# Attention and feed-forward layer: early x tiles, weight casts in short records from the eighth tile on, feed-forward groups inside the last attention steps

## The edit

Eight x tiles get buffers of their own, in the place that fcA takes later; four are asked for at once, and b_out after the eighth. The casts of the feed-forward weights wait until eight tiles are normalised; fcA holds the first half of W_fc's columns instead of the first half of its rows. All casts are cut into rows of 1024 or 2048 elements, in the order partition, block, column. Sixteen of the first super-tile's fc groups are put into steps 28 to 32 of attention and behind it; in steps 29 to 32 the scores are made one step earlier. ScalarE takes over the evacuation of the first four transposed tiles.

```diff
+FILL = {28: 2, 29: 4, 30: 3, 31: 3, 32: 3}
+EARLY = range(29, NA)
...
+        now += [("fc", 0, fc + k) for k in range(FILL.get(i, 0))]
+        fc += FILL.get(i, 0)
...
-    last = [("o", NT - 1, nh) for nh in range(2)]
+    last = [("fc", 0, fc)] + [("o", NT - 1, nh) for nh in range(2)]
+    rest = [("fc", 0, n) for n in range(fc + 1, 32)] + [("fc", s, n) for s in range(1, NS) for n in range(32)]
...
+    sb("xs", [128, 8 * C], F32, 66560)
...
+    PIECES = (range(18, 27), range(16, 18), range(0, 16), range(27, 32))
...
+    def x_tile(t):
+        return A["xs"][:, C * t: C * t + C] if t < 8 else A["xt"][:, C * ((t - 8) % 3): C * ((t - 8) % 3) + C]
...
# TensorE
+        scores(0)
         for i in range(NA):
-            scores(i)
             for g in BEFORE[i]:
                 dense(g)
             turn_weights(i)
+            if i + 1 in EARLY:
+                scores(i + 1)
             for g in AFTER[i]:
                 dense(g)
             if i + 8 < NT:
                 turn_xn_tile(i + 8)
             attend(i)
+            if i + 1 < NA and i + 1 not in EARLY:
+                scores(i + 1)
...
# sync queue
-        for t in range(3):
+        for t in range(4):
             load_x(t)
-        E.dma_start(A["bo"][:], bout_d).then_inc(d_c, 16)
-        for t in range(NT):
+        for t in range(1, NT):
+            if t == 5:
+                E.dma_start(A["bo"][:], bout_d).then_inc(d_bo, 16)
             if t + 3 < NT:
                 E.wait_ge(v_xn, t + 1)
                 load_x(t + 3)
...
# GpSimd queue, behind w_qkv and w_out
-        for kc in range(4):
-            E.dma_start(A["fcA"][:, FF * kc: FF * (kc + 1)], wfcT_d[128 * kc: 128 * (kc + 1), :]).then_inc(d_fa, 16)
-
-        for kc in range(4):
-            E.dma_start(wfc_sc[128 * kc: 128 * (kc + 1), :],
-                        wfcT_d[512 + 128 * kc: 512 + 128 * (kc + 1), :]).then_inc(d_cast, 16)
+        fc_src = wfcT_d.rearrange("(k p) c -> p k c", p=128)
+        fc_sc = wfc_sc.rearrange("(k p) c -> p k c", p=128)
+        pr_src = wprojT_d.rearrange("(f p) c -> p f c", p=128)
+        pr_sc = wpr_sc.rearrange("(f p) c -> p f c", p=128)
...
+        E.wait_ge(v_xn, 8)
+        for b in range(4):
+            E.dma_start(fcA[:, 2 * b: 2 * b + 2, :], fc_src[:, 2 * b: 2 * b + 2, 0: FF // 2]).then_inc(d_fa, 16)
+
         for b in range(8):
-            E.dma_start(wpr_sc[512 * b: 512 * (b + 1), :],
-                        wprojT_d[512 * b: 512 * (b + 1), :]).then_inc(d_cast, 16)
-        E.wait_ge(d_cast, 16 * 12)
...
+            k0, c0 = 2 * (b // 2), 1024 * (b % 2)
+            E.dma_start(fc_sc[:, k0: k0 + 2, c0: c0 + 1024],
+                        fc_src[:, k0: k0 + 2, FF // 2 + c0: FF // 2 + c0 + 1024]).then_inc(d_cf, 16)
+        for b in range(16):
+            E.dma_start(pr_sc[:, 2 * b: 2 * b + 2, :], pr_src[:, 2 * b: 2 * b + 2, :]).then_inc(d_cp, 16)
```

More of the change, by code:

```diff
@@ L77, in dup_width @@
     return 128 - 16 * s
+FILL = {28: 2, 29: 4, 30: 3, 31: 3, 32: 3}
+EARLY = range(29, NA)
 def dense_order():
     first = [("qk", 0, h) for h in range(16)] + [("v", i, nh) for i in range(4) for nh in range(2)]
-    before, after = [], []
+    before, after, fc = [], [], 0
     for i in range(NA):
@@ L89, in dense_order @@
             now += [("qk", s + 1, 4 * j + h) for h in range(4)]
+        now += [("fc", 0, fc + k) for k in range(FILL.get(i, 0))]
+        fc += FILL.get(i, 0)
         before.append(now)
         after.append([("o", i - 2, nh) for nh in range(2)] if i >= 2 else [])
-    last = [("o", NT - 1, nh) for nh in range(2)]
-    return first, before, after, last
-FIRST, BEFORE, AFTER, LAST = dense_order()
-DENSE = FIRST + [g for i in range(NA) for g in BEFORE[i] + AFTER[i]] + LAST
+    last = [("fc", 0, fc)] + [("o", NT - 1, nh) for nh in range(2)]
+    rest = [("fc", 0, n) for n in range(fc + 1, 32)] + [("fc", s, n) for s in range(1, NS) for n in range(32)]
+    return first, before, after, last, rest
+FIRST, BEFORE, AFTER, LAST, REST = dense_order()
+DENSE = FIRST + [g for i in range(NA) for g in BEFORE[i] + AFTER[i]] + LAST + REST
 DENSE_AT = {g: n for n, g in enumerate(DENSE)}
@@ L104 @@
     COUNT.append((_e, _done[_e]))
-ACT_DENSE, DVE_DENSE = _done["act"], _done["dve"]
 def done_with(g):
@@ L138, in build_program @@
     st_sc = nc.dram_tensor("st_sc", [L, C], BF16, kind="Internal").ap()
-    wfc_sc = nc.dram_tensor("wfc_sc", [C // 2, FF], BF16, kind="Internal").ap()
+    wfc_sc = nc.dram_tensor("wfc_sc", [C, FF // 2], BF16, kind="Internal").ap()
     wpr_sc = nc.dram_tensor("wpr_sc", [FF, C], BF16, kind="Internal").ap()
@@ L182, in build_program @@
     sb("fcB", [128, 4 * FF], BF16, 1024)
-    sb("prA", [128, 16 * C], BF16, 33792)
+    sb("hsb", [128, 32 * 512], BF16, 33792)
     sb("xnc", [128, 2 * 4096], BF16, 99328)
-    sb("hsb", [128, 32 * 512], BF16, 115712)
+    sb("prA", [128, 16 * C], BF16, 115712)
     sb("prB", [128, 16 * C], BF16, 148480)
@@ L208, in sem @@
         return stack.enter_context(nc.semaphore("s_" + name))
-    d_c, d_wo, d_xs, d_fa, d_fb, d_cast = (sem("d_" + n) for n in ("c", "wo", "xs", "fa", "fb", "cast"))
+    d_c, d_bo, d_wo, d_xs, d_fa, d_fb, d_cf, d_cp = (
+        sem("d_" + n) for n in ("c", "bo", "wo", "xs", "fa", "fb", "cf", "cp"))
+    d_x0 = [sem("d_x0%d" % n) for n in range(8)]
     d_w = [sem("d_w%d" % n) for n in range(6)]
@@ L214, in build_program @@
     d_st = [sem("d_st%d" % n) for n in range(2)]
-    d_p = [sem("d_p%d" % n) for n in range(3)]
+    d_p = [sem("d_p%d" % n) for n in range(4)]
     d_xn = [sem("d_xn%d" % n) for n in range(2)]
@@ L219, in build_program, with x_landed @@
     d_o = [sem("d_o%d" % n) for n in range(3)]
-    p_d, p_s, p_t, p_o, p_h, p_y = (sem("p_" + n) for n in ("d", "s", "t", "o", "h", "y"))
-    a_d, a_e, a_ln, a_rs, a_pt, a_ot, a_rl, a_g = (
-        sem("a_" + n) for n in ("d", "e", "ln", "rs", "pt", "ot", "rl", "g"))
+    p_d, p_s, p_t, p_o, p_y = (sem("p_" + n) for n in ("d", "s", "t", "o", "y"))
+    a_d, a_e, a_ln, a_rs, a_pt, a_ot, a_g = (
+        sem("a_" + n) for n in ("d", "e", "ln", "rs", "pt", "ot", "g"))
     v_me, v_d, v_va, v_xn, v_xt, v_sm, v_cd, v_pw, v_dup, v_h, v_ac, v_ot = (
         sem("v_" + n) for n in ("me", "d", "va", "xn", "xt", "sm", "cd", "pw", "dup", "h", "ac", "ot"))
-    FC_FIRST = list(range(0, 8)) + list(range(16, 32)) + list(range(8, 16))
+    PIECES = (range(18, 27), range(16, 18), range(0, 16), range(27, 32))
+    FC_FIRST = [fc for piece in PIECES for fc in piece]
     def fc_order(s):
         return FC_FIRST if s == 0 else list(range(32))
+    def x_tile(t):
+        return A["xs"][:, C * t: C * t + C] if t < 8 else A["xt"][:, C * ((t - 8) % 3): C * ((t - 8) % 3) + C]
+    def x_landed(t):
+        return (d_x0[t], 16) if t < 8 else (d_x[(t - 8) % 3], 16 * ((t - 8) // 3 + 1))
     def tensor_engine(E):
@@ L262, in dense @@
                                   start=(kc == 0), stop=(kc == 7))
+                elif kind == "fc":
+                    if kc == 0 and part == 0:
+                        E.wait_ge(d_xn[w % 2], 16 * (w // 2 + 1))
+                    if kc == 0 and w == 0 and part in (0, 16):
+                        E.wait_ge(d_fa if part == 0 else d_fb, 64)
+                    w0 = 2048 * kc + 128 * (part % 16)
+                    x0 = 4096 * (w % 2) + 512 * kc
+                    mm = E.matmul(bank[:], A["fcA" if part < 16 else "fcB"][:, w0: w0 + 128],
+                                  A["xnc"][:, x0: x0 + 512], start=(kc == 0), stop=(kc == 7))
                 else:
@@ L321, in attend @@
             mm.then_inc(p_o, 1)
-        E.wait_ge(d_c, 48)
+        E.wait_ge(d_c, 32)
         for t in range(4):
@@ L327, in tensor_engine @@
             dense(g)
-            if n in (3, 7, 11, 15):
-                turn_xn_tile(4 + n // 4)
+            if n in (4, 7, 10, 13):
+                turn_xn_tile(4 + (n - 4) // 3)
+        scores(0)
         for i in range(NA):
-            scores(i)
             for g in BEFORE[i]:
@@ L339, in tensor_engine @@
             attend(i)
+            if i + 1 < NA and i + 1 not in EARLY:
+                scores(i + 1)
         for g in LAST:
             dense(g)
-        E.wait_ge(v_d, DVE_DENSE)
         for s in range(NS):
[L346 to L360, removed]
+            for g in REST:
+                if g[1] == s:
+                    dense(g)
             for tt in range(4):
@@ L368, in tensor_engine @@
                             E.wait_ge(v_h, 32 * s + (fc + 1 if s > 0 else max(fc_order(0)[:k + 1]) + 1))
-                        if m == 0 and fc in (0, 16, 8):
-                            E.wait_ge(d_p[{0: 0, 16: 1, 8: 2}[fc]], 16)
+                        if m == 0:
+                            for n, piece in enumerate(PIECES):
+                                if fc == piece[0]:
+                                    E.wait_ge(d_p[n], 16)
                         h0 = 512 * fc + 128 * tt
@@ L386, in evacuate @@
```

(136 more changed lines are left out.)

## The program it belongs to

```python
xn = layernorm(x)                       # x: (8, 4096, 1024) f32
# attention in windows of 4 rows, stride 2, 8 heads of 128
qkv = xn @ w_qkv                        # (1024, 3072)
win = qkv[:, idx]                       # idx: starts 0, 2, 4, ...; 4 rows each
attn = softmax(q @ k.T / 32)            # per window and head
y = (attn @ v) @ w_out + b_out
s = zeros.at[:, idx].add(y)             # windows overlap
# feed-forward part
h = square(relu(xn @ W_fc.T))           # (4096, 4096)
y = h @ W_proj.T                        # (4096, 1024)
g = silu(mean of 5 threshold steps(y))  # spikes, each step a compare and an add
out = x + s * g
```

## Where the time went without the edit

| what | value |
|---|---|
| time, median of 3 runs | 1613.58 us (1613.34 to 1735.4) |
| span of the profiled execution, slowest core | 1614.1 us (cores 1608.7 to 1614.1) |
| TensorE busy, VectorE, ScalarE | 1424.0, 649.9, 389.4 us |
| TensorE busy, and granted clock, 125 to 231 us | 2.62 us, 0.53 |
| DMA engines busy, 125 to 231 us | 0.97 |
| TensorE busy, and granted clock, 245 to 450 us | 203.71 us, 1.00 |
| TensorE busy, and granted clock, 650 to 850 us | 173.07 us, 0.92 |
| longest wait of TensorE, for q and k evacuated by ScalarE | 106.7 us, one wait |

### One profiled run, no edit

How to read it: one execution, slowest core, us unless ns; L and a number is a source line. 1 busy time by engine, 2 the same in 40 slices (tenths; PEclk the granted TensorE clock), 3 DMA queues, 4 the chain that set the end, 5 groups by cost and what they waited for, 6 DMA issues and landing times.

```text
span 1614.1 us, 20382 instructions; the slowest of 8 cores (1608.7 to 1614.1 us)
## 1 busy us (share of the span) xinstructions
PE 1424.0 (88%) x7274; PEld 674.7 (42%) x7274; DVE 649.9 (40%) x1172; ACT 389.4 (24%) x654; POOL 19.6 (1%) x34
## 2 busy tenths in 40 slices
PE   1991019999999999669999999999999999999997
PEld 0440005555545554334444444444444444444443
DVE  2330005454545442332452542633624525426335
ACT  0330003333333333213113022031131230220310
POOL 3000000000000000000000000000000000000000
PEclk9996559999999999789999999999999999999998
DMA  9999972122122020534130220210311302201102
GB/s 186 202 173 111 112 105 72 53 73 79 47 79 72 15 98 14 176 92 131 29 119 10 71 86 1 92 65 1 124 34 49 109 1 86 72 1 66 66 1 92
DMA packets 44144, 123.57 MB, mean 77 GB/s; under 512 B 3472, under 2 KB 17936, under 8 KB 41616
## 3 DMA queue, kind: packets, MB, share of 16 engines
q1 hardware_dynamic: 32944, 84.54, 15.7%
q0 software_dynamic: 11104, 37.75, 15.0%
HBM read 113.89 MB, written 46.14 MB: 99 GB/s over the span
## 4 chain that ended last, share of the span: by engine, by line
PE 87%; another core or an unknown queue 7%; DVE 3%; DMA 2%; issue 1%; ACT 1%; SPq 0%; DVEq 0%; ACTq 0%
PE pD L358 27%; PE pO L373 14%; PE pS L373 14%; PE pD L252 14%; PE pD L270 8%; PE pD L261 7%; PE pT L308 1%; DMA xt<-x 1%; PE pS L297 1%; PE pS L294 1%; DMA bo<-b_out 1%; PE pO L319 1%; PE pT L282 1%; DVE cc L517 0%
## 5 line engine op out<-in xcount | busy, mean ns | idle before, releaser
L252 PE MATMUL pD<-xnT,wq 128*128 128x512 bf16 x1024 | 230.7, 384 | 113.7 <-ACT kr L392 106.7
L358 PE MATMUL pD<-xnc,fcA 128*128 128x512 bf16 x1024 | 262.8, 379 | 1.2 <-DVE stt L566 1.2
L358 PE MATMUL pD<-xnc,fcB 128*128 128x512 bf16 x1024 | 262.8, 379 | 0.0
L462 ACT ACTIVATE hrl<-pD 128x512 bf16<-128x512 f32 x256 | 152.8, 597 | 353.2 <-PE pD L358 346.7
L598 DVE TENSOR_TENSOR hsb<-hrl 128x512 bf16<-128x512 bf16 x256 | 107.8, 424 | 303.4 <-ACT hrl L462 294.7
L252 PEld LDWEIGHTS pD<-xnT,wq 128*128 128x128 bf16 x1024 | 100.8, 99 | 237.1 <-issue 119.9
L358 PEld LDWEIGHTS pD<-xnc,fcA 128*128 128x128 bf16 x1024 | 100.1, 98 | 122.3 <-issue 1.7
L358 PEld LDWEIGHTS pD<-xnc,fcB 128*128 128x128 bf16 x1024 | 100.2, 98 | 120.8
L270 PE MATMUL pD<-wo,oT 128*128 128x512 bf16 x512 | 126.3, 404 | 1.3 <-ACT oT L423 1.3
L566 DVE SCALAR_TENSOR_TENSOR stt<-bo,pD 128x512 bf16<-128x512 f32 x60 | 41.3, 688 | 196.2 <-PE pD L270 196.2
L261 PE MATMUL pD<-wq,xnT 128*128 128x512 bf16 x528 | 118.8, 379 | 0.1
(11 more groups left out here) (58 smaller groups left out, 888.9 us busy)
## 6 DMA issues: line engine op xcount, KB each, us to landing
xt<-x SPq DMA_DIRECT2D x32, 512.0 KB, 3.8
xi<-x SPq DMA_DIRECT2D x32, 512.0 KB, 4.8
out<-xi SPq DMA_DIRECT2D x32, 512.0 KB, 3.0
wpr_sc<-w_projT POOLq DMA_DIRECT2D x8, 1024.0 KB, 182.6
xn_sc<-xnT SPq DMA_DIRECT2D x8, 1024.0 KB, 5.0
st_sc<-stt SPq DMA_DIRECT2D x32, 256.0 KB, 2.1
xnc<-xn_sc SPq DMA_DIRECT2D x8, 1024.0 KB, 8.2
sti<-st_sc SPq DMA_DIRECT2D x32, 256.0 KB, 4.8
```

Source lines behind the costliest of these rows:

```text
L252: mm = E.matmul(bank[:], A["wq"][:, base: base + 128], xnT[:, kc, c0: c0 + 512], start=(kc == 0), stop=(kc == 7))
L358: mm = E.matmul(pD[n % 3][:], A["fcA" if kc < 4 else "fcB"][:, w0: w0 + 128], A["xnc"][:, x0: x0 + 512], start=(kc == 0), stop=(kc == 7))
L462: E.activation(A["hrl"][:, h0: h0 + 512], pD[n % 3][:], AF.Relu).then_inc(a_rl, 1)
```

## On the chip

Change in run time: -8.5%.

The changed kernel took 1476.28 us (median) against 1613.46 us for the kernel before in the same comparison: ratio 0.9151, 95% interval 0.9136 to 0.9167, 137 us less. One execution of each kernel was in a slower state (1735.4 and 1742.87 us), and the ratio is of the others.

The account below looks back on a forecast made before the run. TensorE was taken to be starved three times: at the start, in a 107 us wait for an x tile, and by softmax chains ending attention. 1613.6 - 15 - 105 - 38 = 1455 us, range 1432 to 1498.

Parts of the forecast that it names:

- mechanism for the hole: Before the scores of step 3: x tile queued behind xnT's store, whose 1 KB records each wait for a cast packet; 137 us.
- term for the end of attention: 646.4 to 719.3 us, softmax waits: sixteen fc groups (28 us of work) move in, 73 becomes 60; 38 us saved.
- the front: Kernel start: x0 to x3 asked for at once, without b_out; TensorE starts near 25 instead of 43.8; 15 us saved.
- the hole of 107 us: TensorE's wait before the scores of step 3, ended by an x tile's statistics; predicted to shrink to 0 to 15 us.
- The packet size: Software queue's casts: 752 packets left for 12.6 MB, some 17 KB and 2.1 us each.
- The hole's term, 105 us: Wait before the scores of step 3 shrinks to 0 to 15 us; with the half clock after it, 105 us saved.
- the shorter steps: End of attention: scores made earlier shorten the steps to about 11 us, so 73 becomes 60.
- The other side: Queues don't take turns by record, casts half as fast, x starves to near 375 us: about 1700 us; slower, chance 0.02.

## Looking back

### Why the prediction was right, and where its sum was off

The prediction was 1455 us in a range of 1432 to 1498, and faster; the kernel took 1476.28 us, 137 us less than before, where the sum of its terms was 158. Its mechanism for the hole and its term for the end of attention held, and one term, the front, was worth next to nothing.

**The main cause: the hole of 107 us was the long packets of the weight casts, and cutting them closed it.** The prediction said that an x tile stands in the sync queue behind the store of xnT, whose 1 KB records each wait for a cast packet. Measured in the hole, from 130 to 228 us: 310 packets of 8 KB or more in 10.16 MB of cast traffic, some 33 KB and 4.8 us each, and 443 records of the store between them. The store took 149.6 us to land, and VectorE's longest wait for the x tile behind it was 107.1 us. In the changed kernel no store of xnT in the first 300 us took more than 36.5 us, and the scores of step 3 came 110 us earlier. Two runs isolate it. The kernel before with nothing but the short casts took 1530.39 us (ratio 0.9455), about 87 us less, and VectorE's longest wait for an x tile between 80 and 240 us was 6.0 us; the changed kernel with W_proj's casts alone made long again took 1532.32 us, some 52 us more than with short ones, TensorE was busy for 4.4 us out of 67, and the store took 95.8 us. In the second one the x tiles were as early and the casts as late as the change makes them: that alone does not close the hole. (The short casts also come in pieces half as large and in another order of rows; no run separates that from the packet size.) The Trainium skill, page "DMA: Bandwidth & Descriptors", section "Queues, rings and completion order", says that a DMA engine goes round the queues that have work for it and changes only at packet boundaries. The trace agrees in the main: 443 short records got through between 310 long packets, 1.4 for each where strict turns would give 1, and the sync queue had 2.9% of the engines' time while the cast queue had 95.2%.

**The packet size was mis-read, and the error was hidden.** The prediction made it 17 KB and 2.1 us, from a count of packets that also holds tiny ones (159 of the cast queue's 469 in the hole are under 512 bytes), and one packet for each record: 137 us for the store. With 33 KB, 4.8 us and 1.4 records for each packet, 64 records for each engine come to 64 / 1.4 * 4.8 = 219 us if all of them meet such packets. The store landed in 149.6 us because 496 of its 1024 records got through by 113 us, while fcA was still cast in 8 KB packets; the other 528, 33 for each engine, come to 33 / 1.4 * 4.8 = 113 us, and took 115. That 137 lay so near 149.6 was luck.

**The hole's term, 105 us, came out at 100.** All of the hole went (109.7 us), but short records leave the sync queue crowded while the casts last: two stores of the attention result, behind stores of xnT, took 33.54 and 38.23 us to land and held up VectorE's evacuations. Most of that lay under work: VectorE waited 24.0 us for them, TensorE stood idle some 8 us more than before between the scores of step 3 and the attention of step 27, and 9.9 us were lost again there. The prediction had allowed for an x tile to be late, not for this store.

**The step that failed is the front: "I count 15 us"; it was 0.8.** It is true that the x tiles land early and that TensorE's projections start at 23.89 instead of 43.82 us. But the first scores need the v groups, and these need the last piece of w_qkv; the prediction named w_qkv as the limit and didn't size it. Before, that piece landed at 6.0 + 60.5 = 66.5 us, and the v groups began at 76.05, so with that landing no more than 9.5 us could be had. The DMA engines are busy throughout in both kernels (the shares of the two queues below add up to 103.7% in each), and the x tiles brought forward took their share: DMA in the kernel before up to 67 us, and in the changed one up to 75 us:

```profile
q0 software_dynamic: 6374, 6.57, 70.8%
q1 hardware_dynamic: 2769, 6.41, 32.9%
```

```profile
q0 software_dynamic: 6432, 6.69, 62.9%
q1 hardware_dynamic: 4249, 9.14, 40.8%
```

The cast queue has moved the same 6.6 MB when w_qkv is complete, the sync queue 2.7 MB more, and w_qkv is complete 8 us later, at 74.8 us. The v groups follow at once, at 74.92 us, and step 0's scores come when they came before. That it is the bytes, and not a chain of small operations, was shown by asking for the first store of xnT, b_out and x tiles 8 to 10 only after w_qkv, with two of ScalarE's small operations moved out of the way as well: with 4.31 MB moved by the sync queue, w_qkv was complete at 60.0 us and the first scores came at 72.2 instead of 89.1. That kernel was slower all the same, 1497.77 us, because the held tiles then took 45 us to land. When those two operations alone were moved, the v groups again began as the last piece landed, at 70.8 us, and the time was 1483.49 us. The Trainium skill, page "DMA: Bandwidth & Descriptors", section "Issuing engines are not separate DMA queues", says that DMAs issued by different engines run on the same 16 DMA engines and interleave; these landings agree, w_qkv at 74.8 us beside 9.14 MB of the sync queue and at 60.0 beside 4.31 MB.

**The end of attention, 38 us predicted, gave 39.3.** Sixteen fc groups of 1.73 us went into TensorE's idle time, and the stretch became shorter as well, 61.1 us instead of 72.9, since the granted clock no longer fell (1.00 instead of a mean of 0.79): the 26.9 us of idle time went, and the matmuls that had been there took some 33.5 us instead of 46.0. With neither fill nor early scores the changed kernel took 1516.86 us, 37 us more by ratio. The fill without early scores gave nearly all of it: the stretch then took 63.0 us, only 2 us more. The prediction put the shorter steps down to the earlier scores; the work between the waits was enough for most of it. Early scores without the fill were not run.

**The other side didn't come.** Short records were to make casts half as fast. From DRAM to DRAM a KB of cast cost 0.952 * 16 * 98 / 10160 = 0.147 us of an engine in long packets and 0.798 * 16 * 85 / 7240 = 0.150 in short ones.

### What to carry to other kernels

When a small transfer lands late, divide the bytes of each queue by its packets in that stretch: a queue with 33 KB packets keeps 1 KB records waiting in another, and cutting its records was here a cheap cure that needed no change in the order of the loads and no new buffers. Before counting on an earlier start, look for the last input that the first stage needs, and add up all bytes that must land before it; loads brought forward on full DMA engines can push it back, here by 8 us. And fill idle time of a chain-bound stage with independent work first: here the work was worth its own time and some 12 us that the clock gave back, and rearranging the chain added 2 us on top.

### What was not expected of the hardware

Sixteen times shorter cast packets cost almost nothing in the time of the DMA engines: 0.147 against 0.150 us for each KB. And an issue itself can be held up: with the long casts back in the changed kernel, two of the sync engine's groups of DMA issues, 140 to 260 us, look like this (start us, us):

```profile
165.71 22.81 SPq L696 DMA_DIRECT2D st_sc<-stt  x1
188.61 23.76 SPq L692 DMA_DIRECT2D xt<-x  x1
```

Each is one issue that usually takes 0.33 us, and took 23 us while the long casts ran (in the first 300 us of the kernel before, whose casts are long too, no issue of an x tile took more than 4.6 us); the store of xnT was issued just ahead at 150.28. What held the issue isn't shown by any run here.
